# Attention plus mixture of experts on one core: the second quarter's first blocks around the last logits, the routing list's matmuls in groups behind whole blocks, three banks for the down products

## The chip, the core and the metric

One Trainium2 chip, one core of it. The metric is the device time of one execution in microseconds. The kernel before was run three times: 518.5, 518.69 and 523.51 us, median 518.69 us. Five engines work beside each other and meet at semaphores: TensorE (PE in the rows, its weight loads PEld), VectorE (DVE), ScalarE (ACT), GpSimd (POOL) and SyncE (SP), which issues most DMAs.

## The reference, cut to what matters

```
mod = silu(c) @ wmod                                  # six rows: shift, scale and gate for both halves
h = layernorm(x) * (1 + ca) + sa
x = x + ga * attention(h)                             # lightning attention, 16 heads, chunks of 128 tokens
h = layernorm(x) * (1 + cb) + sb
logits = h @ gate_w.T ; the best 4 of 16 experts per token, softmax weights over these 4
shared = (silu(h @ g.T) * (h @ u.T)) @ shared_down.T * sigmoid(h @ shared_gate_vec.T)
sparse = sum over the 4 chosen experts: weight * ((silu(h @ g_e.T) * (h @ u_e.T)) @ down_e.T)
out = x + gb * (shared + sparse)
```

There are 2 x 1024 tokens of width 256, so 16 tiles of 128 tokens; a shared expert of width 704; 16 experts of width 176. All of it is in float32.

## The kernel before, in words

**Attention** runs as a software pipeline over the 16 tiles (two batches of 8 chunks, taken in turn), `for s in range(NT + 8)` on every engine. In its last turns PE has little attention left, and the first quarter of the shared expert fills the holes (`hidden_fill`, `silu_fill`, `copy_fill`, `mult_fill`). The last thing the pipeline gives is the router's logits of tile 15: POOL makes `h2`, PE transposes it (L1366), ACT copies it to `h2T` (L544), PE multiplies by the router (L1383), DVE copies the logits and makes the one-hot choice and the mask of the tile (L956 to L990).

**The shared expert** is done in four quarters of 512 tokens. A quarter has six hidden blocks m = 0 to 5 (`shared_hidden(q, m)`; five whole ones with two halves, gate and up, and a tail block of 64 columns). Each half is 2 matmuls that the rows show as 4. ACT takes silu of the gate half (L554, L558) and copies the up half (L566, L570), POOL multiplies both into `s_hid` (L731). The hidden banks are 0 and 1 for even m, 2 and 3 for odd m. Then come four down products t = 0 to 3 (`shared_down`, L1466, 10 matmuls each in the rows, and `shared_down_tail`, L1470), which ACT scales into `acc` (L641). `s_hid` exists once: POOL's first multiply of a quarter waits until the four down products of the quarter before are done (`at_least(pool, s_y_ready, q * SHARED_T)`). Quarters 0 and 1 lie before the expert jobs, quarters 2 and 3 behind them.

**The routing list** says which token goes to which of 79 jobs of 128 rows. PE counts (`count_tokens`, L1448 to L1453), DVE turns the counts into slots (L1047 to L1061), and then makes for each of 16 tiles 4 pairs of one-hot rows (`row_hot` L1067, `blk_hot` L1068), 64 pairs in all. After each tile PE multiplies the pairs (`place_tokens(t)`, L1459, 4 matmuls, accumulated in bank 4 from t = 0 to t = 15). After t = 15 DVE reads the bank and writes `token_of` and `choice_of` (L1072 to L1078), then `job_expert` (L1083).

**The jobs.** POOL gathers the 128 rows of a job by an indirect DMA (L759) four jobs ahead, and scatters the result of job s - 7 behind each gather (L764). PE runs x (transpose, L1509), g (gate and up, L1516), h (transpose, L1525) and y (down, L1534) of four neighbouring jobs in turn; ACT and DVE stand between.

Each engine's order is its program's order. PE's order between the pipeline and the jobs is written out at the end of the tensor block: count, `shared_out(0)`, then eight times half a hidden block of quarter 1 and two tiles of `place_tokens`, then blocks 4 and 5, `shared_out(1)`, a wait for `job_expert`, the jobs. The down products take banks 6 and 7 in turn, so that t = 2 waits for ACT to have read t = 0. ACT's order there is the tanh of the gate, the four reads of quarter 0, block 0 of quarter 1, the exp of the routing weights, blocks 1 to 5, the four reads of quarter 1. POOL has the six multiplies of quarter 1, then the gathers.

Of the kernel before, what the change touches and what calls it, by code (L numbers as in the profile page):

```python
# [63 lines left out]
def build(nc, x, Wq, Wk, Wv, Wo, Wg1, Wg2, norm_w, c, wmod, router_w, expert_gu, expert_d, shared_gu, shared_d,  # L64
# [5 lines left out]
    with ExitStack() as ctx, ExitStack() as attention, ExitStack() as routing:  # L70
# [239 lines left out]
        w_gu_flat = w_gu[:, :, :, :].rearrange("p e k n -> p (e k n)")  # L310
        w_d_flat = w_d[:, :, :, :].rearrange("p e c n -> p (e c n)")
        ROUTE_BANK, COUNT_BANK = bank[4], bank[5]

        def mod_bank(i):
            return bank[i][0:B, :]

        def down_bank(q, t):
            return bank[6 + t % 2 if q < EARLY or t < 2 else 4 + t % 2][:, 0:D]

# [97 lines left out]
        def _(act):  # L419
# [127 lines left out]
            def silu_shared(q, m):  # L547
                i = q * SM + m
                act.wait_ge(s_gu_ready, 2 * i + 1)
                at_least(act, s_hid_done, i - 1)  # L550
                if i == 0:
                    act.wait_ge(rot_done, NT)
                if m < SF:
                    act.activation(s_silu[m % 2][:, :], bank[2 * (m % 2)], ACT.Silu).then_inc(s_silu_done, 1)  # L554
                else:
                    tail = bank[2 * (m % 2)].rearrange("p (i j t) -> p i j t", j=2, t=P)
                    for j in range(2):
                        last = act.activation(s_silu[m % 2][ST * j:ST * (j + 1), 0:2 * P].rearrange("p (i t) -> p i t", t=P), tail[0:ST, :, j, :], ACT.Silu)  # L558
                    last.then_inc(s_silu_done, 1)
# [47 lines left out]
                copy_k(s - 1)  # L607
                copy_oT(s - 4)

            act.wait_ge(logits_done, NT)  # L610
            act.activation(shared_th[:, :], logits[:, :, E], ACT.Tanh, scale=0.5).then_inc(gate_th_done, 1)

            def job_step(i, u, parts):
                s = i * 4 + u
                if "x" in parts:
# [9 lines left out]
                    at_least(act, y_stored[(u + 1) % 4], (i + (u - 3) // 4) * 16)  # L625
                    act.copy(ys[(u + 1) % 4][:, :], bank[6 + (u + 1) % 2][:, 0:D]).then_inc(ye_done, 1)  # L626

            for q in range(EARLY):
                if q > 0:
                    for m in range(SM):  # L630
                        silu_shared(q, m)
                        copy_shared(q, m)
                        if (q, m) == (1, 0):
                            act.wait_ge(gap_done, 1)
                            act.activation(weight_e[:, :, :], gap[:, :, :], ACT.Exp).then_inc(exp_done, 1)
                if q == 0:
                    act.wait_ge(gates_done, 1)
                for t in range(SHARED_T):
                    n = q * SHARED_T + t
                    act.wait_ge(s_y_ready, n + 1)  # L640
                    act.activation(acc[:, n, :], bank[6 + t % 2][:, 0:D], ACT.Copy, scale=shared_gate[:, n:n + 1]).then_inc(s_y_done, 1)  # L641
            run_jobs(act, job_step)
            for q in late:
                for m in range(SM):
# [513 lines left out]
        def _(pe):  # L1158
# [246 lines left out]
            def hidden_fill(k, i):  # L1405
                if not live(k, LAST):
                    return
                if i < 4:
                    pe.wait_ge(ws_in, 16 * 7)
                    pe.wait_ge(probs_done, HG * NT)  # L1410
                    pe.wait_ge(h2T_done, 2 * SHARED_T - 1)
                shared_hidden(0, i // 2, [i % 2])

            for s in range(NT + 8):
                project_vg(s - 2)
                hidden_fill(s - 5, 7)
                project_y(s - 5)
                attend(s - 3)
                hidden_fill(s - 5, 8)
                mod_columns(s)  # L1420
                hidden_fill(s - 4, 6)
                hidden_fill(s - 5, 9)
                modulate_rows(s - 1, 0)
                router_logits(s - 7)
                hidden_fill(s - 3, 1)
                new_state(s - 3)
                transpose_x(s)
                output_rows(s - 3)
                fold_gate(s - 1)
                hidden_fill(s - 3, 2)  # L1430
                transpose_g1(s)
                scores(s - 2)
                hidden_fill(s - 3, 3)
                transpose_h2(s - 6)
                transpose_qk(s - 1)
                hidden_fill(s - 3, 4)
                hidden_fill(s - 5, 10)
                hidden_fill(s - 5, 11)
                project_qk(s)
                transpose_o(s - 4)  # L1440
                modulate_rows(s - 1, 1)
                hidden_fill(s - 3, 5)
                hidden_fill(s - 2, 0)
# [11 lines left out]

            def place_tokens(t):
                pe.wait_ge(hot_done, t + 1)
                for k in range(TOPK):
                    last = pe.matmul(ROUTE_BANK[:, 0:NJ], row_hot[:, t, k, :], blk_hot[:, t, k, :],  # L1459
                                     start=(t + k == 0), stop=(t == LAST and k == TOPK - 1))  # L1460
                if t == LAST:
                    last.then_inc(tokens_ready, 1)
# [25 lines left out]

            def y_bank_free(q, t):
                if q < EARLY:  # L1490
                    at_least(pe, s_y_done, q * SHARED_T + t - 1)
                elif q > EARLY:
                    pe.wait_ge(result_done, finished_count(q - 1, "o", t))

            experts = {}

            def load_expert(job):
                experts[job] = pe.value_load(job_expert[0:1, job:job + 1], min_val=0, max_val=E - 1)

            def job_step(s, parts):  # L1500
# [17 lines left out]
                    last.then_inc(gu_ready, 1)  # L1518
                if s < NJ:
                    load_expert(s)  # L1520
                if "h" in parts:
                    pe.wait_ge(hid_done, s - 1)
                    at_least(pe, hidT_done, s - 3)
                    for h in range(2):
                        last = pe.transpose(bank[4 + u % 2][0:HC, h * P:(h + 1) * P], hid[u % 2][:, h * HC:(h + 1) * HC], ident[:, :])  # L1525
                    last.then_inc(hidT_ready, 1)
                if "y" in parts:
                    e = experts.pop(s - 3)
                    if s == 3:
                        pe.wait_ge(s_y_done, EARLY * SHARED_T)  # L1530
                    pe.wait_ge(hidT_done, s - 2)
                    at_least(pe, ye_done, s - 4)
                    for h in range(2):
                        last = pe.matmul(bank[6 + (u + 1) % 2][:, 0:D], hidT[(u + 1) % 2][:, h, :],  # L1534
                                         w_d_flat[:, bass.ds(e * (2 * D) + h * D, D)], start=(h == 0), stop=(h == 1))
                    last.then_inc(ye_ready, 1)

            count_tokens()
            shared_out(0)
            for t in range(NT):  # L1540
                if t % 2 == 0:
                    shared_hidden(1, t // 4, [t // 2 % 2])
                place_tokens(t)
            for m in range(4, SM):
                shared_hidden(1, m)
            shared_out(1)
            pe.wait_ge(experts_done, 1)
            pe.wait_ge(tokens_done, 2)
            pe.wait_ge(w_e_in, 32)
            for s in range(NJ + 3):  # L1550
# [66 lines left out]
```

## Time and profile before

| | us |
|---|---|
| median of 3 runs | 518.69 |
| the profiled execution, whole | 520.8 |
| its span on the core | 519.0 |
| last h2 transpose (PE) to the first transpose of a job | 201.66 to 256.64 |
| list of one-hot pairs on DVE | 212.66 to 239.75 |
| jobs, first to last transpose | 256.64 to 449.21 |
| granted TensorE clock, mean | 0.987 |

Times in the rows are counted from the span's start. A timeline row has the start, the length of the merged stretch, the engine, the line, the operation with output and inputs, the count, and in brackets the idle time before it and what ended it. Matmuls are pipelined: the distance from one start to the next is what a group costs PE, the length is a little more. In the rows of a table of stages the last three numbers are the granted clock of TensorE as a share of full speed, the DMA share and GB/s.

### The profile page before, as it was taken

To read this page: it belongs to the slowest core of one execution; us is meant where nothing else is said; L and a number is where in the kernel's file an instruction comes from. 1 tells how busy PE (TensorE), PEld (TensorE's weight loads), DVE (VectorE), ACT (ScalarE), POOL (GpSimd) and SP (SyncE) were. 2 spreads that over 40 slices of the span, in tenths; PEclk is the share of its full clock that TensorE was granted. 3 is DMA by queue.
4 is the path that set the end of the run, shared out by engine and by line. 5 is a ranking of instruction groups with operands and counts; after the bars stand their busy time and mean duration, and the time that the engine had idled before them with its cause. 6 is when DMAs were issued, how large, how long until landed. Compare 5 with 4: busy or idle time off the path is not lost.

```text
span 519.0 us, 9697 instructions
## 1 busy us (share of the span) xinstructions
PE 492.9 (95%) x2770; PEld 323.1 (62%) x2770; DVE 302.6 (58%) x866; ACT 208.5 (40%) x550; POOL 320.0 (62%) x326
## 2 busy tenths in 40 slices
PE   5799999999998887998999999999999999999996
PEld 4256666667666444753677777777777767745645
DVE  1589999999998434999022322222222222279996
ACT  2455665565563243052234343333433333324030
POOL 2437988788786464012467777777777777666140
PEclk9989999999999898899999999999999999999999
DMA  8959000000000002720133333333333333329911
GB/s 280 364 186 358 12 12 21 12 12 21 11 13 22 11 10 69 139 39 0 43 92 105 104 103 104 102 99 103 103 106 104 105 103 100 95 79 353 324 34 62
DMA packets 36507, 52.12 MB, mean 100 GB/s; under 512 B 6557, under 2 KB 29997, under 8 KB 36335
## 3 DMA queue, kind: packets, MB, share of 16 engines
q1 hardware_dynamic: 27759, 28.96, 18.0%
q0 software_dynamic: 7584, 20.72, 12.9%
q10 hardware_dynamic: 1120, 1.87, 1.1%
q8 instruction: 26, 0.43, 0.3%
q14 instruction: 18, 0.15, 0.1%
HBM read 36.98 MB, written 14.56 MB: 99 GB/s over the span
## 4 chain that ended last, share of the span: by engine, by line
PE 53%; POOL 20%; issue 14%; DVE 10%; DMA 2%; ACT 1%; SPq 0%; POOLq 0%; DVEq 0%
PE score_bank L1401 11%; POOL y_rows L764 10%; POOL xg L759 10%; PE x_bank L1222 6%; PE v_bank L1236 5%; PE o_bank L1291 3%; PE score_bank L1265 3%; DVE row_hot L1067 3%; PE score_bank L1516 3%; PE y_bank L1352 3%; DVE blk_hot L1068 2%; PE o_bank L1466 2%; PE y_bank L1466 2%; PE o_bank L1288 2%; PE o_bank L1251 2%
## 5 line engine op out<-in xcount | busy, mean ns | idle before, releaser
L1095 DVE TENSOR_TENSOR hid<-sg,score_bank 128x176 f32<-128x176 f32 x79 | 26.7, 338 | 155.1 <-ACT sg L622 155.1
L1516 PE MATMUL score_bank<-w_gu,xeT 128*128 x316 | 106.7, 460 | 0.7 <-ACT xeT L618 0.7
L764 POOL DMA_INDIRECT y_rows<-ys,choice_of x79 | 78.0, 988 | 30.0 <-issue 21.6
L759 POOL DMA_INDIRECT xg<-h_rows,token_of x79 | 76.7, 971 | 29.0 <-issue 23.2
L1401 PE MATMUL score_bank<-h2T,ws_gu 128*128 128x512 f32 x160 | 74.7, 609 | 1.7 <-issue 1.7
L731 POOL TENSOR_TENSOR s_hid<-s_silu,s_up 128x512 f32<-128x512 f32 (+1 forms) x24 | 35.1, 1468 | 63.6 <-ACT s_up L566 48.3
L1516 PEld LDWEIGHTS score_bank<-w_gu,xeT 128*128 128x128 f32 x316 | 53.7, 190 | 17.7 <-issue 0.9
L698 POOL TENSOR_TENSOR rms<-ss_eps,half_neg 128x16 f32<-128x16 f32 x16 | 46.5, 2909 | 19.4 <-DVE ss_eps L917 19.1
L1401 PEld LDWEIGHTS score_bank<-h2T,ws_gu 128*128 128x128 f32 x160 | 29.5, 192 | 32.0 <-issue 31.8
L622 ACT ACTIVATE sg<-score_bank 128x176 f32<-128x176 f32 x79 | 25.1, 317 | 57.8 <-PE score_bank L1516 57.8
L1534 PE MATMUL o_bank<-w_d,hidT 88*128 x160 | 41.2, 379 | 0.0
L1534 PE MATMUL y_bank<-w_d,hidT 88*128 x156 | 40.1, 379 | 0.0
L878 DVE TENSOR_TENSOR probs_all<-score_bank,decay_t 128x512 f32<-128x512 f32 x64 | 39.6, 680 | 0.0
L1222 PE MATMUL x_bank<-w_qk,hT 128*128 128x512 f32 x64 | 32.5, 633 | 0.6 <-ACT hT L465 0.6
L680 POOL TENSOR_TENSOR rope_b<-qk,rope_t 128x256 f32<-128x256 f32 x16 | 17.7, 1105 | 22.0 <-ACT qk L474 21.9
L1509 PE MATMUL score_bank<-ident,xg 128*128 128x128 f32 x158 | 30.5, 275 | 0.6 <-DMA xg<-h_rows,token_of 0.6
L1236 PE MATMUL v_bank<-w_vg,hT 128*128 128x512 f32 x64 | 30.2, 594 | 0.0
L618 ACT COPY xeT<-score_bank 128x256 f32<-128x256 f32 x79 | 29.6, 376 | 1.4 <-PE score_bank L1509 0.6
L1534 PEld LDWEIGHTS o_bank<-w_d,hidT 88*128 88x128 f32 x160 | 27.2, 190 | 2.3
L1509 PEld LDWEIGHTS score_bank<-ident,xg 128*128 128x128 f32 x158 | 21.6, 141 | 10.1 <-DMA xg<-h_rows,token_of 2.5
L626 ACT COPY ys<-y_bank 128x256 f32<-128x256 f32 x39 | 14.5, 373 | 33.3 <-PE y_bank L1534 33.3
L1534 PEld LDWEIGHTS y_bank<-w_d,hidT 88*128 88x128 f32 x156 | 26.5, 190 | 2.1
(191 smaller groups left out, 900.7 us busy)
## 6 DMA issues: line engine op xcount, KB each, us to landing
w_gu<-y_rows SPq DMA_DIRECT2D x16, 512.0 KB, 6.4
w_gu<-in_expert_gu SPq DMA_DIRECT2D x1, 5632.0 KB
w_d<-in_expert_d SPq DMA_DIRECT2D x1, 2816.0 KB
h_rows<-h SPq DMA_DIRECT2D x16, 128.0 KB, 1.7
out_rows<-result SPq DMA_DIRECT2D x16, 128.0 KB, 1.7
x_all<-in_x SPq DMA_DIRECT2D x2, 640.0 KB, 9.3
ws_gu<-in_shared_gu SPq DMA_DIRECT2D x2, 640.0 KB, 7.6
xg<-h_rows,token_of POOLq DMA_INDIRECT x79
```

Source lines behind the costliest of these rows:

```text
L618: act.copy(xeT[u % 2][:, :, :], bank[u % 2][:, 0:D].rearrange("p (k t) -> p k t", k=KC)).then_inc(xeT_done, 1)
L698: pool.tensor_tensor(rms[k % B][:, :], ss_eps[k % B][:, :], half_neg[:, :], ALU.pow).then_inc(rms_done, 1)
L731: pool.tensor_tensor(s_hid[:, m, 0:n], s_silu[m % 2][:, 0:n], s_up[m % 2][:, 0:n], ALU.mult).then_inc(s_hid_done, 1)
L759: pool.indirect_dma_start(xg[s % 4][:, :], None, h2_rows, bass.IndirectOffsetOnAxis(ap=token_of[:, s:s + 1], axis=0)).then_inc(gathered[s ...
L764: pool.indirect_dma_start(y_rows, bass.IndirectOffsetOnAxis(ap=choice_of[:, s:s + 1], axis=0), ys[s % 4][:, :], None).then_inc(y_stored[s ...
L878: dve.tensor_tensor(probs[k % B][:, g], score_bank[g][:, :, :], decay_t[:, g, :, :], ALU.mult).then_inc(probs_done, 1)
L1222: last = pe.matmul(x_bank[:, :], hT[k % B][:, c, :], w_qk[:, c, :], start=(c == 0), stop=(c == KC - 1))
L1236: last = pe.matmul(v_bank[:, :], hT[k % B][:, c, :], w_vg[:, c, :], start=(c == 0), stop=(c == KC - 1))
L1401: last = pe.matmul(bank[2 * (m % 2) + g], ws_gu[:, k, g, m * P:(m + 1) * P], h2T[:, k, q * 512:(q + 1) * 512], start=(k == 0), stop=(k == ...
L1509: last = pe.transpose(bank[u % 2][:, k * P:(k + 1) * P], xg[u][:, k * P:(k + 1) * P], ident[:, :])
L1516: last = pe.matmul(bank[2 + (u + 1) % 2][:, 0:2 * I_E], xeT[(u + 1) % 2][:, k, :], w_gu_flat[:, bass.ds(e * (KC * 2 * I_E) + k * 2 * I_E, ...
L1534: last = pe.matmul(bank[6 + (u + 1) % 2][:, 0:D], hidT[(u + 1) % 2][:, h, :], w_d_flat[:, bass.ds(e * (2 * D) + h * D, D)], start=(h == 0) ...
```

## The change

Nothing is computed in another way; the order and the banks change.

- Before and behind the last router product (tile 15) PE runs three halves of quarter 1: gate of block 0 before it, up of block 0 and gate of block 1 behind it. The count comes behind them; then up of block 1, then `shared_out(0)`.
- Block 2 whole, tiles 0 to 3 of `place_tokens`, block 3, tiles 4 to 6, block 4, tiles 7 to 9, the tail block 5, tile 10; then tiles 11 and 12 each ahead of a down product of quarter 1 (t = 0, 1), their tails, tiles 13 to 15, and down products 2 and 3 with tails.
- Down product t = 2 of quarter 0 has bank 4, of quarter 1 bank 5; t = 3 has bank 6. `place_tokens(0)`, which writes bank 4, waits for ACT's reads of quarter 0; down product 2 of quarter 1 waits for DVE's first tile of the list, behind which bank 5 is free.
- ACT takes block 0, the tanh, block 1, the four reads of quarter 0, blocks 2 to 5, the exp, the four reads of quarter 1. The tanh therefore stands behind block 0, and the exp is the last function before the jobs' silu.
- The waits for `job_expert` and for `acc` go from ahead of the jobs to where they are needed: before the load of job 0's expert, and before the h step of step 3. POOL's and DVE's programs are as they were.

```diff
+        DOWN_BANKS = ((6, 7, 4, 6), (6, 7, 5, 6), (6, 7, 4, 5))
         def down_bank(q, t):
-            return bank[6 + t % 2 if q < EARLY or t < 2 else 4 + t % 2][:, 0:D]
+            return bank[DOWN_BANKS[min(q, EARLY)][t]][:, 0:D]
...
-            act.wait_ge(logits_done, NT)
-            act.activation(shared_th[:, :], logits[:, :, E], ACT.Tanh, scale=0.5).then_inc(gate_th_done, 1)
...
+            silu_shared(1, 0)
+            copy_shared(1, 0)
+            act.wait_ge(logits_done, NT)
+            act.activation(shared_th[:, :], logits[:, :, E], ACT.Tanh, scale=0.5).then_inc(gate_th_done, 1)
+            silu_shared(1, 1)
+            copy_shared(1, 1)
+            act.wait_ge(gates_done, 1)
+            for t in range(SHARED_T):
+                keep_shared(0, t)
+            for m in range(2, SM):
+                silu_shared(1, m)
+                copy_shared(1, m)
+            act.wait_ge(gap_done, 1)
+            act.activation(weight_e[:, :, :], gap[:, :, :], ACT.Exp).then_inc(exp_done, 1)
+            for t in range(SHARED_T):
+                keep_shared(1, t)
             run_jobs(act, job_step)
...
+            def hidden_next(k, m, halves):
+                if not live(k, LAST):
+                    return
+                pe.wait_ge(h2T_done, LAST)
+                shared_hidden(1, m, halves)
...
                 modulate_rows(s - 1, 0)
+                hidden_next(s - 7, 0, [0])
                 router_logits(s - 7)
+                hidden_next(s - 7, 0, [1])
+                hidden_next(s - 7, 1, [0])
...
             def place_tokens(t):
                 pe.wait_ge(hot_done, t + 1)
+                if t == 0:
+                    pe.wait_ge(s_y_done, SHARED_T - 1)
...
                 if q < EARLY:
-                    at_least(pe, s_y_done, q * SHARED_T + t - 1)
+                    at_least(pe, s_y_done, q * SHARED_T + (1 if t == 3 else 0))
+                    if q == 1 and t == 2:
+                        pe.wait_ge(hot_done, 1)
...
             count_tokens()
+            shared_hidden(1, 1, [1])
             shared_out(0)
-            for t in range(NT):
-                if t % 2 == 0:
-                    shared_hidden(1, t // 4, [t // 2 % 2])
+            shared_hidden(1, 2)
+            for t in range(4):
                 place_tokens(t)
-            for m in range(4, SM):
-                shared_hidden(1, m)
-            shared_out(1)
-            pe.wait_ge(experts_done, 1)
+            shared_hidden(1, 3)
+            for t in range(4, 7):
+                place_tokens(t)
+            shared_hidden(1, 4)
+            for t in range(7, 10):
+                place_tokens(t)
+            shared_hidden(1, 5)
+            place_tokens(10)
+            pe.wait_ge(s_hid_done, 2 * SM - 1)
+            for t in range(2):
+                place_tokens(11 + t)
+                y_bank_free(1, t)
+                shared_down(1, t)
+            pe.wait_ge(s_hid_done, 2 * SM)
+            for t in range(2):
+                shared_down_tail(1, t)
+            for t in range(13, NT):
+                place_tokens(t)
+            for t in range(2, SHARED_T):
+                y_bank_free(1, t)
+                shared_down(1, t)
+            for t in range(2, SHARED_T):
+                shared_down_tail(1, t)
```

## Rows read from the trace of the kernel before

**Rows 1.** The page: busy time by engine.
```profile
PE 492.9 (95%) x2770; PEld 323.1 (62%) x2770; DVE 302.6 (58%) x866; ACT 208.5 (40%) x550; POOL 320.0 (62%) x326
```
**Rows 2.** Table of stages: length, busy PE, PEld, DVE, ACT, POOL, clock, DMA share, GB/s.
```profile
202.00:205.30 3.30, 0.72 (x6) 0.54 (x6) 3.06 (x12) 0.98 (x4) 1.51 (x2) 0.93 0.53 137
205.30:207.50 2.20, 2.20 (x31) 2.02 (x31) 0.14 (x2) 0.00 (x0) 0.00 (x0) 0.50 0.73 136
207.50:212.00 4.50, 4.50 (x19) 3.67 (x16) 3.95 (x10) 0.00 (x0) 0.00 (x0) 0.54 0.77 134
```
**Rows 3.** Timeline of PE around the last logits and the count.
```profile
201.66 0.44 PE L1366 MATMUL y_bank<-ident,h 128*128 128x128 f32 x2 [0.48 <-POOL h L723]
203.15 0.60 PE L1383 MATMUL y_bank<-w_r,h2T 128*128 128x32 f32 x4 [1.05 <-ACT h2T L544]
205.28 0.39 PE L1448 MATMUL v_bank<-mask,before 128*128 128x256 bf16 x1 [1.53 <-DVE mask L990]
207.55 4.42 PE L1466 MATMUL o_bank<-ws_d,s_hid 128*128 128x256 f32 x10
```
**Rows 4.** Timeline of DVE: start of the chain, first and last of the 64 pairs, one blocked instruction.
```profile
207.74 0.17 DVE L1047 TENSOR_SCALAR count_i<-v_bank 128x16 int32<-128x16 f32 x1 [2.30 <-PE v_bank L1453]
212.66 0.32 DVE L1067 TENSOR_SCALAR row_hot<-iota_b,slot_row,row_value 128x128 bf16<-128x128 bf16 x1
225.35 1.37 DVE L1067 TENSOR_SCALAR row_hot<-iota_b,slot_row,row_value 128x128 bf16<-128x128 bf16 x1
239.51 0.24 DVE L1068 TENSOR_SCALAR blk_hot<-iota_b,slot_blk 128x79 bf16<-128x79 bf16 x1
241.83 0.24 DVE L1078 TENSOR_TENSOR choice_of<-slot_code,slot_empty 128x79 int32<-128x79 int32 x1
```
**Rows 5.** Timeline of POOL: multiplies beside DVE, the first gather, the first scatter.
```profile
201.57 1.94 POOL L731 TENSOR_TENSOR s_hid<-s_silu,s_up 128x512 f32<-128x512 f32 x2
225.41 1.26 POOL L731 TENSOR_TENSOR s_hid<-s_silu,s_up 128x512 f32<-128x512 f32 x1 [21.89 <-ACT s_up L566]
247.07 0.72 POOL L731 TENSOR_TENSOR s_hid<-s_silu,s_up 128x256 f32<-128x256 f32 x1 [1.41 <-ACT s_up L570]
247.99 1.21 POOL L759 DMA_INDIRECT xg<-h_rows,token_of  x1 [0.19 <-issue]
264.22 1.01 POOL L764 DMA_INDIRECT y_rows<-ys,choice_of  x1 [1.26 <-ACT ys L626]
```
**Rows 6.** Timeline of PE from the last tile of the list to the first jobs.
```profile
239.81 0.33 PE L1459 MATMUL x_bank<-blk_hot,row_hot 128*128 128x79 bf16 x4 [0.72 <-DVE blk_hot L1068]
239.97 3.67 PE L1401 MATMUL score_bank<-h2T,ws_gu 128*128 128x512 f32 x8
243.47 1.88 PE L1392 MATMUL score_bank<-h2T,ws_gu_tail 128*128 128x512 f32 x4
251.49 2.42 PE L1466 MATMUL o_bank<-ws_d,s_hid 128*128 128x256 f32 x10 [0.56 <-ACT acc L641]
256.64 0.66 PE L1509 MATMUL score_bank<-ident,xg 128*128 128x128 f32 x4
257.98 1.45 PE L1516 MATMUL score_bank<-w_gu,xeT 128*128 x4 [0.68 <-ACT xeT L618]
```
**Rows 7.** A finer table of stages, PE alone: busy, clock, DMA share, GB/s.
```profile
165.00:170.50 5.50, 2.87 (x26) 1.00 0.08 28
172.00:174.00 2.00, 2.00 (x4) 0.50 0.00 0
```
**Rows 8.** Table of stages, half a microsecond: the first gather's data, columns as in rows 2.
```profile
250.00:250.50 0.50, 0.50 (x4) 0.27 (x4) 0.00 (x0) 0.00 (x0) 0.46 (x1) 1.00 0.64 205
```

**Rows 9.** Timeline of ACT: the first table load, and the first of the two near block 1.
```profile
1.24 1.28 ACT L422 ACT_TABLE_LOAD   x1 [1.24 <-PEq L1611]
225.25 1.28 ACT L635 ACT_TABLE_LOAD   x1
```
**Rows 10.** The page's DMA issues: the input of the first silu.
```profile
c_raw<-in_c SPq DMA_DIRECT2D x1, 2.0 KB, 1.9
```

More of the change, by code:

```diff
@@ L626, in job_step, with keep_shared @@
                     act.copy(ys[(u + 1) % 4][:, :], bank[6 + (u + 1) % 2][:, 0:D]).then_inc(ye_done, 1)
[L628 to L641, printed above, removed]
+            def keep_shared(q, t):
+                n = q * SHARED_T + t
+                act.wait_ge(s_y_ready, n + 1)
+                act.activation(acc[:, n, :], down_bank(q, t), ACT.Copy, scale=shared_gate[:, n:n + 1]).then_inc(s_y_done, 1)
+            silu_shared(1, 0)
[14 more added lines that the diff above has]
+                keep_shared(1, t)
             run_jobs(act, job_step)
@@ L1497, in load_expert @@
             def load_expert(job):
+                if job == 0:
+                    pe.wait_ge(experts_done, 1)
                 experts[job] = pe.value_load(job_expert[0:1, job:job + 1], min_val=0, max_val=E - 1)
@@ L1520, in job_step @@
                     load_expert(s)
+                if s == 3:
+                    pe.wait_ge(s_y_done, EARLY * SHARED_T)
                 if "h" in parts:
@@ L1528, in job_step @@
                     e = experts.pop(s - 3)
-                    if s == 3:
-                        pe.wait_ge(s_y_done, EARLY * SHARED_T)
                     pe.wait_ge(hidT_done, s - 2)
```

## The prediction

> **What bounds the kernel now.** I read the busy times first: TensorE is busy 95% of the span [rows 1]; the other engines are at 62% or less. So a change of order can only win PE's holes, its slow stretches, or work that stands on its line while something else could run. Then the table of stages, for the place of the holes. From 202 to 205.3 us PE is busy 0.72 of 3.3 us at a mean clock of 0.93, and the clock is at 0.50 from 205.3 to 207.5 and at 0.54 up to 212: half speed, 1.2 in place of 2.4 GHz, through the count and the first down product [rows 2]. Third the timelines, for who waits for whom between the pipeline's end (201.66) and the first job (256.64). PE waits 1.05 us for the last `h2T` and 1.53 us for the last mask [rows 3]. DVE starts the list's arithmetic at 207.74, its 64 pairs at 212.66, and ends them at 239.75 [rows 4]. PE places the last tile at 239.81, and then still has 16.8 us of its own work (block 3's second half and block 4, the tail, four down products) before the first job's transpose at 256.64 [rows 6]. So two chains meet there: DVE's list, and PE's work that was left for after it. From the first job on everything hangs on the loop, and behind it the quarters 2 and 3; none of that is edited. What the change is worth is therefore how much earlier the first transpose of a job starts.
>
> **Part 1, three halves around the last logits.** A whole hidden block costs PE 3.50 us (start 239.97 to start 243.47, [rows 6]), a half 1.75. After the last transpose at 201.66, which costs about 0.22, the gate half runs from 201.88 to 203.63. The logits were due at 203.15 [rows 3], so they are 0.5 us late. Their 0.4 us and the two other halves take PE to 207.5; the mask, which stood at 205.28 and is now due at about 205.75, is long there. The count starts 2.2 us later than before, but PE was never idle, so I take full clock. At half clock the count took 2.27 us (205.28 to 207.55, [rows 3]). It is 2432 columns by its counts, so 2.03 us of streaming at 1.2 GHz and 1.01 at 2.4: I take 1.2 us (bounds 1.0 and 2.27). Counts are ready at 208.8 against 207.74: DVE's chain starts 1.1 us **later**. What hangs on ScalarE: the tanh stands behind block 0 and would run at about 206.8, before the counts, so DVE waits for nothing new. POOL and SP have nothing moved past them; the h2 store and the load of the down weights stay where they were.
>
> **Part 2, the first down products.** Two products with tails cost 5.15 us at full clock (251.49 to 256.64, [rows 6]), one alone about 2.26; the first one, at half clock, stands with 4.42 [rows 3], so 2 us come back. The bank for t = 2 takes away two waits, one per quarter, of 0.6 us (0.56 in [rows 6]). PE: count until 208.7, up of block 1 until 210.45, four products until 220.75.
>
> **Part 3, what this does to DVE.** Here lies the price. One pair costs 0.374 us, and 64 cost 23.95; the list took 27.09 (212.66 to 239.75, [rows 4]). The missing 3.14 us are three instructions that took about 1.3 in place of 0.3 us, one of them at 225.35 lasting 1.37 until 226.72, beside a POOL multiply from 225.41 to 226.67 [rows 4, 5]. Two more stand in the same way beside the next two multiplies; so each multiply that falls into the list costs it 1.05 us. Before, only blocks 0, 1 and 2 fell into it. After, all six do: POOL's block 0 waits for quarter 0's four down products, because `s_hid` exists once, so it can't start before 220.8, although its inputs are ready at about 206.6. Then blocks 0 and 1 run back to back until 223.4 and cost 2.3 us (one pair's worth gets through between). Block 2 comes at 225.1, 3 at 229, 4 at 233, 1.05 us each, and the tail, 0.72 long [rows 5], at 238, costs 0.6. Sum 6.05 against 3.14, **2.9 us more**. The bounds are 3.1 (no more than now) and 7.0 (every multiply in full: 5 times 1.26 and 0.72). I take 6.05, for the rows show the price of one. List: 208.8 + 4.92 (207.74 to 212.66) = 213.7, and 213.7 + 23.95 + 6.05 = 243.7, 4.0 us later than 239.75.
>
> **Part 4, PE beside the list.** Block 2 to 224.25, tiles 0 to 3, block 3 to 228.4, tiles 4 to 6 (tile 6 is ready at 227.6), block 4 to 232.3. Tile 9 is ready at 233.2 or, if block 4's multiply hits it, 234.3: PE waits 1 to 2 us. The tail to 236.2, tile 11 ready at 237.2: a wait of 0.9. Down products 0 and 1 with tiles 11 and 12, until 242.7. Then tile 15 at 243.8: a wait of 0.8. These waits cost nothing by themselves, as PE has just **5.5 us** left behind the last pair: 0.3 of placing and 5.15 of the last two down products. Before it was 16.9. First job: 243.7 + 5.5 = **249.2**, against 256.64.
>
> **Part 5, the other roads to the first job.** `choice_of` stood at 242.07, 2.3 us after the last pair [rows 4], of which I take off 0.4 since no multiply stands beside it: 245.7. POOL is free by then (before it was at its multiplies until 247.79), so the first gather starts at 245.9. Issue 1.21 us, and its data moved until about 250.5, 2.5 us after its start at 247.99 [rows 5, 8]. It lands at about 248.5, 0.7 us before PE is there. The second, 1.5 later, is due at 249.9: PE waits 0.4 us for it, but job 0's g step would wait for ACT until 1.34 us behind the first transpose anyway (256.64 to 257.98, [rows 6]). `job_expert` is ready at about 248.7, beside the first transpose. The wait for `acc` at step 3 is met early. Each of these costs zero while PE's down products cover it; without that cover, the gather would set the start at 248.5.
>
> **Part 6, the exp at the end.** Silu is then reloaded in the jobs' first steps, a load of 1.28 us that stood in the middle of block 1 before, beside that of exp [rows 9]. It comes after the copies for jobs 0 and 1, at about 250.7, and job 0's silu is due at 251.9. Bounds: 0, if it hides, and 1.3, if it runs only after the wait for PE. The first load of all began at 1.24 us [rows 9], 0.5 us after ACT and SP began to issue, while the silu behind it needed a DMA of 1.9 us [rows 10]: it ran ahead of the wait. So I take 0.1 and keep both ends.
> The Trainium skill, ScalarE: Activation LUTs, section What ACT_TABLE_LOAD costs, puts a switch at 1.28 us of load plus 1.38 of drain, 2.66 us; an estimate by it makes the sum 1.4 us worse.
>
> **Sum.** List start +1.1, stalls +2.9, work behind the list 16.9 to 5.5 = -11.4, silu +0.1: **-7.3 us**. The loop keeps its phase, since the first scatter (7.58 us behind the first transpose, [rows 5, 6]) follows PE, and POOL and PE shift together. The profiled execution took 520.8 (span 519.0), so it becomes 513.5; it stands 2.1 above the median of 518.69, to which I apply the same difference: **511.4**.
>
> **Rivals.** (a) *Fewer stalls*: the multiplies cost the list no more than the 3.1 of now. The list ends at 240.8, where PE's own work also stands (232.3 plus 8.3 us for the tail, products 0 and 1 with tails and the tiles), so the first job starts at 246.3, with its gather (243.0 + 2.6) just ahead. -10.2 with the silu, so **508.5**. For it: nothing measured says that back-to-back multiplies add up. Against: one instruction per multiply was held until its end, three times in three.
> (b) *The clock falls in the new waits.* From 165 to 170.5 PE was busy 2.87 of 5.5 us, and then ran at 0.50 [rows 7]. From 232.3 to 237.4 I expect 2 to 3 us of idling in 5. Then down product 0 takes 2 us more, of which the wait for tile 15 takes up 0.8 to 1: -6.2 or, with all 2 us counting, -5.3: **512.9**.
> (c) *No gain that shows.* A wait that I place wrongly, such as block 0's multiply for a still later down product, or job 0's gather and silu late together by 3 us: -3, **515.7**.
> (d) *Slower*: rival (b)'s half clock, but held from tile 9 to the jobs. That is 12.3 us of full-speed work between 232.3 and 249.2 (the tail 1.75, two times 5.15, the tiles), which would cost 12.3 more, less the 3 us of waits it fills: first job at 258.5, +1.9, **520.6**. It decides once the half clock covers more than 10.4 us of work. Against it: the spell after 205.3 lasted under 7 us with PE busy throughout [rows 2].
> That the change doesn't do what it says, the half blocks not filling the hole at 202, would need another wait there; ScalarE's and POOL's parts of block 4 and the tail of quarter 0 are done by 202.4 and 203.5, so I see none.
>
> **Chances.** Forecast 0.58 (its own range 510.2 to 512.4), (a) 0.12, (b) 0.17, (c) 0.09, (d) 0.04. The range 508.4 to 514.6 holds the forecast, (a), (b) and the nearer end of (c), with the count at half clock (+1) and the silu load (+1.3) inside. A measurement of this kernel can tell about 1%, 5.2 us: faster means under 513.5. The forecast and (a) are there, and two thirds of (b): faster 0.80, same 0.16, slower 0.04.
>
> **What would show it.** Right: clock 1.00 from 202 to 212, count in about 1.2 us; DVE's first pair at 213.7; POOL's blocks 0 and 1 back to back right behind 220.8; the 64 pairs over 30 us; PE's last wait of 0.8 us before tile 15; first job at about 249.2 with no wait for its gather; the jobs' rhythm and everything behind shifted as a whole. Wrong: a list of 27 us (then (a)), a clock of 0.5 near 237 (b), a wait of PE before the jobs for the gather or of g for silu (c).

## The result, and the profile after

Over 11 runs each the changed kernel took 515.25 us in the median (512.24 to 519.25) and the kernel before 521.51 (518.5 to 524.04). The ratio is **0.9871**, 95% interval 0.9848 to 0.9895: 6.7 us faster (5.5 to 7.9). I had forecast 7.3 us faster and 511.4 us, with a range up to 514.6. The gain came as forecast within 0.6 us; the time did not, since the median that I started from, 518.69 of three runs, lay 2.8 us under that of eleven. All ratios are of fast runs against runs of the kernel before taken beside them, and one run of that kernel, of 1760.02 us, is slow and left out.

The profiled execution of the changed kernel took 515.25 us, its span is 513.4 against 519.0. The table of stages, columns as in [rows 2], for the stretch where the clock had been at half:

```profile
202.00:205.30 3.30, 2.82 (x13) 1.75 (x13) 2.56 (x8) 2.16 (x6) 2.53 (x3) 1.00 0.34 74
205.30:207.50 2.20, 2.20 (x6) 0.96 (x6) 1.32 (x8) 0.63 (x2) 0.00 (x0) 1.00 0.70 164
207.50:212.00 4.50, 4.50 (x41) 2.73 (x40) 1.85 (x8) 0.91 (x4) 0.00 (x0) 1.00 0.77 136
```

PE is busy 2.82 of the 3.3 us in which it had 0.72, and the clock stays at 1.00. The timeline of PE around the last logits and the count, which answers to [rows 3]:

```profile
202.68 0.44 PE L1371 MATMUL y_bank<-ident,h 128*128 128x128 f32 x2 [0.48 <-ACT s_silu L559]
202.96 1.88 PE L1406 MATMUL score_bank<-h2T,ws_gu 128*128 128x512 f32 x4
204.68 0.53 PE L1388 MATMUL y_bank<-w_r,h2T 128*128 128x32 f32 x4
205.04 3.68 PE L1406 MATMUL score_bank<-h2T,ws_gu 128*128 128x512 f32 x8
208.56 0.27 PE L1462 MATMUL v_bank<-mask,before 128*128 128x256 bf16 x1
209.94 1.96 PE L1406 MATMUL score_bank<-h2T,ws_gu 128*128 128x512 f32 x4
```

This execution is 1.02 us later at the last h2 transpose than that of before (202.68 against 201.66, [rows 3]): that was lost before 40 us, in the start and its loads, where nothing is edited. So the stages must be compared from that transpose on. The three halves lie around the logits as the code has them; the count takes 1.38 us (208.56 to 209.94) in place of 2.27. POOL and DVE, which answer to [rows 4, 5]:

```profile
215.03 0.32 DVE L1072 TENSOR_SCALAR row_hot<-iota_b,slot_row,row_value 128x128 bf16<-128x128 bf16 x1
222.13 1.34 DVE L1072 TENSOR_SCALAR row_hot<-iota_b,slot_row,row_value 128x128 bf16<-128x128 bf16 x1
223.39 1.30 DVE L1073 TENSOR_SCALAR blk_hot<-iota_b,slot_blk 128x79 bf16<-128x79 bf16 x1
244.34 0.23 DVE L1073 TENSOR_SCALAR blk_hot<-iota_b,slot_blk 128x79 bf16<-128x79 bf16 x1
246.43 1.46 DVE L1085 TENSOR_TENSOR scratch<-block_end,iota_f 1x1264 f32<-1x1264 f32 x1
```

```profile
222.11 2.53 POOL L736 TENSOR_TENSOR s_hid<-s_silu,s_up 128x512 f32<-128x512 f32 x2 [17.58 <-PE o_bank L1486]
246.82 2.15 POOL L764 DMA_INDIRECT xg<-h_rows,token_of  x1 [8.05 <-DVE choice_of L1083]
249.27 0.96 POOL L764 DMA_INDIRECT xg<-h_rows,token_of  x1 [0.30 <-issue]
```

Two neighbouring list instructions on DVE are held beside POOL's two multiplies back to back, and the 64 pairs take 29.54 us (215.03 to 244.57) in place of 27.09. Where PE waits for the list, from 234 to 239 us, its clock stays at 1.00 (columns as in [rows 2]):

```profile
234.00:239.00 5.00, 3.13 (x20) 1.65 (x20) 5.00 (x20) 2.94 (x6) 2.03 (x2) 1.00 0.00 0
```

PE from the last tile to the jobs, which answers to [rows 6]:

```profile
244.63 0.33 PE L1475 MATMUL x_bank<-blk_hot,row_hot 128*128 128x79 bf16 x4 [0.32 <-DVE blk_hot L1073]
244.79 2.40 PE L1482 MATMUL v_bank<-ws_d,s_hid 128*128 128x256 f32 x10
250.90 0.41 PE L1529 MATMUL score_bank<-ident,xg 128*128 128x128 f32 x2 [0.92 <-DMA xg<-h_rows,token_of]
252.09 0.44 PE L1529 MATMUL score_bank<-ident,xg 128*128 128x128 f32 x2 [0.78 <-DMA xg<-h_rows,token_of]
```

Only the two last down products stand behind the last tile, and then PE **waits 0.92 us for the first gather's rows**. From the last h2 transpose to the first job's transpose it is 48.22 us; it was 54.98 (201.66 to 256.64). From there to the end nothing moved in this execution: 262.5 us (250.90 to 513.4) against 262.4.

| from the last h2 transpose, us | before | forecast | after |
|---|---|---|---|
| count starts | 3.6 | 5.9 | 5.9 |
| first pair of the list | 11.0 | 12.0 | 12.35 |
| last pair ends | 38.1 | 42.0 | 41.9 |
| first gather starts | 46.3 | 44.2 | 44.1 |
| first job's transpose | 55.0 | 47.5 | 48.2 |

### The profile page after: what moved, and what is told of

It is laid out like the page before. It is cut to its first block, busy times and chain, and to the rows that moved or that the text cites. A ratio compares the mean times of both kernels' runs of the same rounds, so it can differ in the third digit from the quotient of the medians.

```text
span 513.4 us, 9700 instructions
## 1 busy us (share of the span) xinstructions
PE 490.1 (95%) x2770; PEld 320.9 (62%) x2770; DVE 304.3 (59%) x866; ACT 208.2 (41%) x550; POOL 321.2 (63%) x326
## 3 DMA queue, kind: packets, MB, share of 16 engines
q10 hardware_dynamic: 1120, 1.87, 1.1%
## 4 chain that ended last, share of the span: by engine, by line
PE 84%; DVE 10%; DMA 2%; issue 2%; POOL 1%; ACT 1%; SPq 0%; DVEq 0%; POOLq 0%; ACTq 0%
PE score_bank L1536 18%; PE score_bank L1406 11%; PE o_bank L1554 7%; PE y_bank L1554 6%; PE x_bank L1227 6%; PE v_bank L1241 5%; PE score_bank L1529 3%; DVE row_hot L1072 3%; PE o_bank L1296 3%; PE score_bank L1270 3%; PE y_bank L1357 3%; DVE blk_hot L1073 2%; PE x_bank L1547 2%; PE o_bank L1293 2%; PE v_bank L1547 2%
## 5 line engine op out<-in xcount | busy, mean ns | idle before, releaser
L1406 PE MATMUL score_bank<-h2T,ws_gu 128*128 128x512 f32 x160 | 73.1, 602 | 1.6 <-issue 1.6
```

Source lines behind the costliest of these rows:

```text
L1406: last = pe.matmul(bank[2 * (m % 2) + g], ws_gu[:, k, g, m * P:(m + 1) * P], h2T[:, k, q * 512:(q + 1) * 512], start=(k == 0), stop=(k == ...
```

## The experiments

**The halves taken back.** e1 is the changed kernel with blocks 0 and 1 of quarter 1 behind the count, and on ACT the tanh ahead of block 0 again. The edit of PE:

```diff
-                hidden_next(s - 7, 0, [0])
                 router_logits(s - 7)
-                hidden_next(s - 7, 0, [1])
-                hidden_next(s - 7, 1, [0])
...
             count_tokens()
-            shared_hidden(1, 1, [1])
+            shared_hidden(1, 0)
+            shared_hidden(1, 1)
```

> The changed kernel with its part 1 undone: the three halves of quarter 1 stand behind the count again (blocks 0 and 1 whole), and ACT's tanh stands ahead of block 0. Theory A (the halves fill the hole before the count, and keep the clock up): the count starts about 1.2 us earlier, but at a clock of 0.50, the first blocks behind it run at half speed until about 212, the four down products of quarter 0 end some 6 us later than 221.9, block 4 and the tail at about 242, and PE's own work, not the list, sets the first job: 2 to 3 us later against the last h2 transpose than in the changed kernel (48.2 us), so about 50.5. Theory B (the half clock costs nothing there, since DVE's list decides anyway): the list starts 1.2 us earlier, and the first job comes 0 to 1.2 us earlier.

Ratio to the kernel before 0.9938 (0.9909 to 0.9968), 518.02 us. Timeline of PE:

```profile
204.78 0.44 PE L1371 MATMUL y_bank<-ident,h 128*128 128x128 f32 x2 [0.48 <-POOL h L728]
208.54 0.40 PE L1459 MATMUL v_bank<-mask,before 128*128 128x256 bf16 x1 [1.52 <-DVE mask L995]
210.81 8.95 PE L1406 MATMUL score_bank<-h2T,ws_gu 128*128 128x512 f32 x16
249.32 0.63 PE L1472 MATMUL x_bank<-blk_hot,row_hot 128*128 128x79 bf16 x12
255.90 0.41 PE L1526 MATMUL score_bank<-ident,xg 128*128 128x128 f32 x2 [0.93 <-DMA xg<-h_rows,token_of]
```

The wait before the count is back, the count takes 2.27 us, and the two blocks behind it take 8.8 us where 7.0 is full speed. The last pair is ready 40.2 us behind the h2 transpose, earlier than in the changed kernel, but PE comes to the last tiles only at 44.5, and the first job stands at 51.12: 2.9 us later, as theory A had it. The halves are worth about 2.9 us, only because PE's own work would otherwise end after the list.

**The down products put last.** e2 has all four down products of quarter 1 behind the last tile.

```diff
-            place_tokens(10)
-            pe.wait_ge(s_hid_done, 2 * SM - 1)
-            for t in range(2):
-                place_tokens(11 + t)
...
+            for t in range(10, NT):
+                place_tokens(t)
+            shared_out(1)
```

> The changed kernel, but quarter 1's four down products all stand behind the list's last tile. Theory A (the gain is the work that no longer stands behind the list): 5.15 us more of PE's work lie behind tile 15, and one wait of 0.5 us for ACT's read, less the 0.9 us for which PE waited for the gather: the first job 4 to 5 us later than in the changed kernel, 52.5 to 53 us behind the last h2 transpose in place of 48.2. If the longer idling before tile 15 drops the clock, up to 3.5 us more. Theory B (the gain came from the banks and the clock): within 1 us of the changed kernel.

Ratio 1.0009 (0.9988 to 1.0030), 521.22 us: **the whole gain is gone**. Timeline of PE, and its table of stages (columns as in [rows 2]):

```profile
246.52 0.45 PE L1475 MATMUL x_bank<-blk_hot,row_hot 128*128 128x79 bf16 x4 [1.04 <-DVE blk_hot L1073]
246.77 4.62 PE L1482 MATMUL o_bank<-ws_d,s_hid 128*128 128x256 f32 x10
259.47 0.66 PE L1529 MATMUL score_bank<-ident,xg 128*128 128x128 f32 x4
```
```profile
236.00:246.50 10.50, 4.01 (x28) 1.88 (x27) 10.46 (x48) 3.11 (x7) 1.99 (x2) 0.76 0.00 0
246.50:251.00 4.50, 4.48 (x14) 3.67 (x15) 3.82 (x9) 0.00 (x0) 2.14 (x1) 0.50 0.00 0
```

The last tile is placed 42.1 us behind the h2 transpose, as in the changed kernel; then it is 12.95 us to the first job and not 6.27. The difference of 6.7 us is 5.15 for two down products, 2.4 for a half clock that came after PE had been busy 4.0 of 10.5 us (12.7 us for four products where 10.3 is full speed), less the 0.9 of the gather's wait. So the place of the two products also keeps the clock up, which my sum had not counted. Its first job stands at 55.04 us, where that of the kernel before stands at 54.98.

**The multiplies taken out of the list.** e3 gives blocks 0 and 1 a place of their own.

```diff
+        s_hid_next = sb("s_hid_next", [P, 2, 512])
+        def hid_block(q, m):
+            return s_hid_next[:, m, :] if q == 1 and m < 2 else s_hid[:, m, :]
...
-                if m == 0:
+                if m == (2 if q == 1 else 0):
                     at_least(pool, s_y_ready, q * SHARED_T)
```

> The changed kernel with a place of their own for quarter 1's first two hidden blocks, so that POOL multiplies them ahead of and at the start of the list and not back to back inside it (to make room, five small index tiles share the place of two that are dead by then, and DVE waits for its own choice_of before job_expert's table). Theory A (each POOL multiply inside the list holds DVE for its length): the 64 pairs take 27.1 in place of 29.5 us and the first job comes 2.4 us earlier against the last h2 transpose (45.8). Theory B (the multiplies' cost is hidden by PE's own work): list shorter, the first job no earlier than 0.5 us.

Ratio 0.9874 (0.9842 to 0.9907), 513.71 us. POOL and PE:

```profile
204.75 1.27 POOL L742 TENSOR_TENSOR s_hid_next<-s_silu,s_up 128x512 f32<-128x512 f32 x1 [3.29 <-ACT s_up L573]
209.65 1.32 POOL L742 TENSOR_TENSOR s_hid_next<-s_silu,s_up 128x512 f32<-128x512 f32 x1 [3.63 <-ACT s_up L573]
241.94 2.27 POOL L770 DMA_INDIRECT xg<-h_rows,token_of  x1 [6.57 <-DVE choice_of L1089]
```
```profile
246.15 0.41 PE L1536 MATMUL score_bank<-ident,xg 128*128 128x128 f32 x2 [1.06 <-DMA xg<-h_rows,token_of]
247.34 0.44 PE L1536 MATMUL score_bank<-ident,xg 128*128 128x128 f32 x2 [0.79 <-DMA xg<-h_rows,token_of]
247.62 2.42 PE L1543 MATMUL score_bank<-w_gu,xeT 128*128 x4
```

The list took 27.67 us, 1.87 less, and the first job came at 46.46, 1.76 earlier. I had expected 2.4, since I had put the two multiplies at more than they cost; and PE, which was through with its own work at 45.4, then waited 1.06 us for the gather. But the first g product ran at half speed (2.42 us for the usual 1.35) behind the two waits for gathers, and the fifth job's transpose stands 54.9 us behind the h2 transpose against 55.2 (254.60 - 199.69, 257.87 - 202.68): almost all given back. (Two profiles of the changed kernel lie 1.4 us apart at the fifth job, as shown under *The levels*, so these 0.3 us are within the scatter.) No gain in time shows beside the changed kernel.

**The clock in the attention pipeline.** e4 puts 18 transposes of the identity into PE's two holes near 169 and 171 us.

```diff
+                keep_clock(s - 2, 4)
                 transpose_o(s - 4)
...
+                keep_clock(s - 2, 14)
                 hidden_fill(s - 2, 0)
```

> The changed kernel with 18 transposes of the identity into a bank that nobody reads, in the two holes of PE before the first block of quarter 0 (0.55 and 1.65 us, near 169 and 171 us), after which its clock is at 0.5 for some 3 us. Theory A (the clock falls because of these holes, and the three levels in which the runs of both kernels lie, 2.6 us apart, are the presence of such stretches): no stretch at 0.5 near 172, all runs near 512.4, the median 2 to 3 us under that of the changed kernel (515.25). Theory B (levels come from elsewhere, such as the start of the DMAs): the levels stay and the median moves by 1.7 us at most.

513.87 us, six runs from 512.21 to 515.21, ratio 0.9873 (0.9842 to 0.9905). The profile has a clock of 1.00 from 160 to 180 us, but so have those of e3, e5, e6 and e7, which lack these transposes and have the same two waits of 0.55 and 1.65 us there. The levels did not vanish, and the interval does not tell 1.5 us. **Inconclusive**, with the forecast of a median 2 to 3 us lower not met; the profiles of e3, e5, e6 and e7 speak against the waits alone as the cause.

**What held the first gather.** In e5 job_expert's three instructions stand ahead of the pairs, in e7 the three short instructions for the routing weights stand behind choice_of and ahead of job_expert's. The edit of e7:

```diff
+            link(dve.tensor_reduce(weight_sum[:, :], weight_e[:, :, :], AX.X, ALU.add))
+            link(dve.reciprocal(weight_rec[:, :], weight_sum[:, :]))
+            link(dve.tensor_tensor(weight[:, :, :], weight_e[:, :, :], weight_rec[:, :].unsqueeze(2).to_broadcast([P, NT, TOPK]), ALU.mult))
             link(dve.tensor_tensor(job_ge[:, :, :], block_end[0:1, :].unsqueeze(1).to_broadcast([1, NJ, E]),
```

> The changed kernel with job_expert's three instructions on DVE (3.1 us) ahead of the list's pairs and not behind choice_of, where they run beside POOL's first gather. Theory A (the first gather took 2.15 in place of 1.21 us because DVE's large two-input compare, which starts 0.4 us before it, holds POOL until its end): the first gather takes 1.2 us or less and its rows are there 3.0 us after its start, so PE waits under 0.3 us for it; the list is 3.1 us later and the first job 2.3 us later than in the changed kernel (50.5 us behind the last h2 transpose). Theory B (a first indirect DMA after 8 us of idling costs 2.15 by itself): it takes 2.1 again and the first job is 3.1 later (51.3).

> The changed kernel with DVE's three short instructions for the routing weights (0.7 us) between choice_of and job_expert's table, so that the first gather starts before the table's large compare. Theory A of e5: the gather takes about 1.2 us, PE's wait for its rows falls from 0.92 to under 0.3, the first job comes 0.6 to 0.9 us earlier, though job_expert is 0.7 to 1.7 us later (250.3 to 251.3 on the changed kernel's clock), which can hold the second step. Theory B: gather 2.1 us, wait 0.9.

The first gather, in e5 and then in e7, with DVE's compare of e7:

```profile
247.13 1.21 POOL L764 DMA_INDIRECT xg<-h_rows,token_of  x1 [6.93 <-DVE choice_of L1087]
```
```profile
243.95 1.21 POOL L764 DMA_INDIRECT xg<-h_rows,token_of  x1 [8.05 <-DVE choice_of L1083]
245.46 1.20 POOL L764 DMA_INDIRECT xg<-h_rows,token_of  x1 [0.30 <-issue]
```
```profile
244.35 1.46 DVE L1089 TENSOR_TENSOR scratch<-block_end,iota_f 1x1264 f32<-1x1264 f32 x1
```

1.21 us in both, after 7 and 8 us of idling: theory B is out. In every kernel where the compare began just before the first gather (the changed one, e1, e2, e3, e4, e6) it took 2.14 to 2.27, and in each it ended 1.07 to 1.08 us behind the compare's end; where the compare began after it (e7, e8) or was long done (before, e5), it took 1.21. In e7 PE waits no time for the first gather and the first job comes at 47.30 us, 0.92 earlier. But now the compare stands in front of the second gather, which starts 0.35 us before the compare's end (245.46 against 245.81) and takes 1.20 in place of 0.96 us: the hold has moved. PE waits 1.06 us for the second gather, and at the fifth job 0.8 us is left, less than the 1.4 us between two profiles of the changed kernel. By time: e7 514.31 us, ratio 0.9872 (0.9842 to 0.9901), no difference from the changed kernel; e5, with the list 3.1 us later, 517.44 us, 0.9941 (0.9916 to 0.9967), first job at 50.58 for 50.5 expected.

**The banks.** e6 has banks 6 and 7 in turn for quarters 0 and 1 again.

```diff
-        DOWN_BANKS = ((6, 7, 4, 6), (6, 7, 5, 6), (6, 7, 4, 5))
+        DOWN_BANKS = ((6, 7, 6, 7), (6, 7, 6, 7), (6, 7, 4, 5))
```

> The changed kernel with two banks for the down products of quarters 0 and 1, as before the change. Theory A (the third bank takes away a wait of 0.6 us in quarter 0 that lies off the path, since the list decides, and in quarter 1 nothing, since the last three tiles lie between): PE waits 0.6 us once, the first job 48.2 us behind the last h2 transpose as in the changed kernel, within 0.2; no difference in time. Theory B (the banks bring their two waits): 1.2 us later.

First job at 48.04 us, 515.01 us, ratio 0.9890 (0.9856 to 0.9923): no difference. PE waited once, 0.89 us in quarter 0, and the third bank is worth nothing here.

**The levels.** Three more profiles, nothing edited.

> The kernel before, unchanged, for one more profile. The runs of one kernel lie in levels 2.6 us apart (518.5, 521.1, 523.8 for the kernel before; 512.4, 515.1, 517.5 for the changed one), with granted clocks of 0.997, 0.988 and 0.983, and 1.000, 0.993 and 0.989. Theory A (levels are stretches at half clock that come or stay away in a stretch of the attention pipeline where PE idles a little): a profile in another level than 520.8 lacks, or has more, such stretches, in the first 100 us or near 172, and the stage from the last h2 transpose to the first job is 55.0 us in each. Theory B (levels come from that stage): its length differs by 2.6 us.

> As e9_before_again: the same kernel before, a third profile, for the same two theories.

> The changed kernel, unchanged, for a second profile. Theory A of e9: the stage from the last h2 transpose to the first job is 48.2 us again (within 0.3), whatever the level of the run; what differs from 513.4 us of span lies in stretches at half clock elsewhere. Theory B: the stage differs by 1 us or more.

From the last h2 transpose to the first job: 54.95 and 54.88 us in the two of before (54.98 in the first), 48.33 in the one of the changed kernel (48.22 in the first). But at 520.45, 521.73 and 516.23 us, with clocks of 0.986, 0.986 and 0.993, none of the three is of another level than the first profiles, so they can't tell theory A from B. What can are the profiles of other kernels, which have the same order on PE up to the last h2 transpose, but for the transposes of the identity in e4 and e8:

| profiles | clock, 20 to 45 us | clock, 160 to 180 us | last h2 transpose at, us |
|---|---|---|---|
| e3, e4, e5, e7 | 1.00 | 1.00 | 199.6 to 199.8 |
| e6, e8 | 0.93 | 1.00 | 200.5, 200.4 |
| before (three), changed (two) | 0.93 | 0.91 | 201.3 to 202.7 |
| e1, e2 | 0.86, 0.87 | 0.91 | 204.8, 204.4 |

So 5 us between executions arise ahead of the stage that the change edits, and they go with stretches at half clock. e4, at 1.00 in both, has the stage at 48.23 all the same. That these stretches are the 2.6 us steps in the runs of one kernel is likely, but not shown, as no kernel has profiles in two levels. What decides whether they come stays open too.

Theory A of e11 fails in one point: part of the scatter lies behind the first job. In e11 PE waits for the fourth job's gather, at a clock of 1.00, where it waited for none in the first profile:

```profile
255.70 0.44 PE L1529 MATMUL score_bank<-ident,xg 128*128 128x128 f32 x2 [1.17 <-DMA xg<-h_rows,token_of]
```

Its fifth job stands at 56.60 us for 55.19, and from the first job to the end it takes 264.4 us for 262.5. From the last h2 transpose to the end this execution is 4.5 to 4.7 us shorter than the three of before (317.3 to 317.4); the first profile of the changed kernel was 6.6 us shorter. A single profile therefore tells no difference of 1 us behind the first job.

**Together.** e8 has the edits of e3, e4 and e7, and 14 more such transposes ahead of the first two jobs (8 and 6):

```diff
+                    if s < 2:
+                        for _ in range(8 if s == 0 else 6):
+                            pe.transpose(x_bank[:, 0:P], ident[:, :], ident[:, :])
```

> All three: blocks 0 and 1 of quarter 1 in a place of their own, the routing weights ahead of job_expert's table, and transposes of the identity in PE's holes near 169 and 171 us and in front of the first two jobs (14 more). If the parts add up (list 1.9 us shorter, gather's wait 0.9 gone, no stretch at half clock in the jobs' start, which took back 1.2 us in e3, nor near 172): the first job 45.5 us behind the last h2 transpose, the median at 510.5 to 511.5, 4 us under the changed kernel. If levels come from elsewhere: 512.5 to 513.5.

**511.01 us, ratio 0.9810** (0.9782 to 0.9839), which lies clear of the changed kernel's 0.9848 to 0.9895: the best of all, about 3 us under the changed kernel. PE in front of the jobs:

```profile
245.76 1.09 PE L1544 MATMUL x_bank<-ident 128*128 128x128 f32 x8
246.69 0.38 PE L1548 MATMUL score_bank<-ident,xg 128*128 128x128 f32 x2
247.16 0.87 PE L1544 MATMUL x_bank<-ident 128*128 128x128 f32 x6
248.09 1.35 PE L1555 MATMUL score_bank<-w_gu,xeT 128*128 x4
```

The median came as forecast, the first job did not: it stands at 46.30 us, for 45.5. The eight transposes ahead of it run 0.93 us, until 246.69; by an estimate from the 1.9 us between a gather's issue and its rows in the other runs, the rows could be used at 245.8 (242.68 + 1.21 + 1.93), which would be 45.4. The g product runs at full speed, and the fifth job's transpose stands at 53.07, 2.1 us ahead of the changed kernel's first profile (253.46 - 200.39 against 55.19), more than the 1.4 us by which that kernel's two profiles differ. How the 3 us split between the four edits was not tried.

## Why the prediction was right or wrong

**The mechanism was right in its main points.** Part 1: the halves cost the logits 0.5 us and the list 1.35 (12.35 against 11.0; 1.1 forecast, the count took 1.38 for 1.2), and the clock stayed up; e1 shows what they save. Part 3: all six multiplies fall into the list and each holds DVE until its own end; the price was 2.45 us more against 2.9, because two back to back cost 2.1 and not 2.3, the next three 1.0 each, and the tail 0.4 and not 0.6. Part 4: I had put PE's waits before tile 9 (1 to 2 us), tile 11 (0.9) and tile 15 (0.8); they came before tiles 9, 10, 11 and 15 (0.16, 0.46, 1.26 and 0.32 us), 2.2 us in sum, without costing anything, and the clock held, so rival (b) did not occur. The last pair ended 41.9 us behind the h2 transpose, for 42.0, which is closer than the parts: the list began 0.3 us later than forecast, and its stalls came to 5.6 us for 6.05. Part 2: the banks' two waits went, and e6, which has one of them again, shows that it weighs nothing; they do not stand in the sum. Part 6: the reload of silu ran from 252.95 to 254.24 right behind the second copy and cost PE 0.1 to 0.2 us,

```profile
252.95 1.28 ACT L620 ACT_TABLE_LOAD   x1
254.24 0.32 ACT L620 ACTIVATE sg<-score_bank 128x176 f32<-128x176 f32 x1
```

with no time between load and silu, so the 1.38 us of drain of the Trainium skill (ScalarE: Activation LUTs, What ACT_TABLE_LOAD costs) is not seen here, while its 1.28 us for the load is.

**A step that failed: part 5**, "It lands at about 248.5, 0.7 us before PE is there." Two sizes in it were wrong. The first gather's issue took 2.15 us, since DVE's compare of 1264 elements, which I had left beside it at no cost, holds it for 0.94 us; and rows can be used 1.9 us behind the end of the issue (248.97 to 250.90), where I had read the end of the packets, 1.3 us behind it (249.20 to 250.5 in the kernel before). So the rows came 4.1 us behind the gather's start and not 2.6. That put the gather in place of PE's down products, which were done at 47.3: 0.92 us of waiting, and the forecast of 47.5 became 48.2. I had named the hold between POOL and DVE in part 3 and looked for it in one direction only. With a first gather of 1.21 us the first job stood at 47.30 (e7), 0.2 from my number.

**The step that made the range miss: the sum's last line**, "it stands 2.1 above the median of 518.69, to which I apply the same difference". Three runs in levels 2.6 us apart gave me two of the lowest level, and so a median of that level. Of the eleven runs of the kernel before these two are the only ones there; five lie between 521.2 and 521.7 and four at 523.5 to 524.0. The same -7.3 from 521.5 would be 514.2, and with the range moved up by the same 2.8 us the measured 515.25 lies inside it. My bar for faster, under 513.5, stood on the same median: 515.25 is above it, although the ratio is 1.3% under 1 and clear of it. The profiled execution itself (520.8, clock 0.987) lay in the middle level, so its own forecast of 513.5 was 1.75 under the 515.25 of the profile after, of which 1.0 arose before the last h2 transpose and 0.7 in the first gather.

Rival (a) didn't come, and e3 shows that its price was too good: with a list of 27.7 us the first job stood at 46.46 and not at the 44.6 of the rival (246.3 less 201.66), since then the gather, not PE, sets the start; "with its gather just ahead" has the same two sizes wrong as part 5.

## What to carry to other kernels

When a serial list on one engine and a heap of free work on another must both end before the next stage, what counts is the work that is left after the list's last element: move it ahead of the last elements, down to what the next stage's own start-up covers, and the waits that this opens cost nothing as long as the clock stays up, which it did here and did not in e2. Look at which instructions of other engines hold the list's, and which of theirs the list's engine holds, and at the first transfer of the next stage, for it comes to stand on the path as soon as the work in front of it is gone. And before a number is set on a level, look at how the runs lie: three runs of a kernel whose times come in steps make no median to build on.

## What the runs showed of the hardware that was not expected

- A VectorE operation with two inputs, on a single partition and 1264 elements wide (1.46 us), that began 0.3 to 0.4 us before an indirect DMA's issue on GpSimd stretched the issue from 1.21 to 2.14 us or more, in six kernels; the issue ended 1.07 to 1.08 us behind the operation's end each time. An issue that began 0.35 us before the operation's end took 1.20 us for 0.96 (e7), and one that had begun 0.4 us before the operation was not stretched (1.21 us, e7). A reduction of one input, as long (1.46 us), that ran on for 0.35 us beside the third gather's issue in e7 did nothing (0.95 us).
- In e3 a half-speed product (2.42 for 1.35 us) followed two waits of PE of 1.06 and 0.79 us; none followed waits of 0.92 and 0.78 or of 0.96 and 0.73 us in the two profiles of the changed kernel.
- Half-clock stretches near 30 and 172 us were there in some executions and not in others, among kernels with the same order on PE up to there. Near 172 the two waits just before, 0.55 and 1.65 us, were the same with the stretch (before, changed) and without it (e3, e5, e6, e7). The last h2 transpose came up to 5 us later where they were there.
